# Two attentions with shorter lead-ins, norms worked by halves, and turning products of 64 rows

### What is the reference?

```python
h = _layernorm(x) * (1 + ca) + sa
x = x + ga * _L0_attn_ref(h, ...)          # causal, 16 heads of 8, ALiBi
h = _layernorm(x) * (1 + cb) + sb
x = x + gb * _L0_ffn_ref(h, ...)           # rmsnorm, top 2 of 8 experts, silu(W1 y) * (W2 y), W3
h = _layernorm(x) * (1 + ca) + sa
x = x + ga * _L1_attn_ref(h, ...)          # layernorm again, 8 heads of 16
h = _layernorm(x) * (1 + cb) + sb
x = x + gb * _L1_ffn_ref(h, ...)           # fp4 of input, weights and hidden; silu(gate) * up

# _L1_attn_ref, its end: rows of the result are eighths of the sequence, heads are summed away
att = jnp.einsum('bhst,bhtd->bhsd', p, v)
out = att.reshape(S, B, D, H).sum(axis=-1).reshape(B, S, D)
```

### What does the change do?

- The first product of the modulation (`MC`) comes ahead of the turning of the normalized input, with 14 zero products ahead of it; the turning has 4 and 2 zero products in place of 22 and 0. The scaling of the query weights stands between a norm's question and its answer.
- The norm ahead of the experts goes by halves; the mean square comes from ScalarE's `Square` with a sum; turned halves have a bank each; `y_low` is taken from PSUM. 26 zero products in place of 34.
- The norm ahead of the second attention goes by halves, the first half's moments before the second half of the last expert's sum is finished; 31 and 2 zero products in place of 38 and 0.
- Second attention: `places` is widened to 128 rows with zeros; one zero product in place of two before a score tile of the first set; three before the first `M` of each attention; `K` 1 is made earlier.
- `OT` of the second attention: 8 products over 64 rows and 64 columns by pairs, from two strided copies, in place of 32 over 128 rows. The second copy of the last group is VectorE's.
- Order at the end of both attentions: `full_tail` and `causal_tail`, below. The four zero products before the last `M` of the second attention are gone; four stand before its last `OT`.
- Last stage: the second half of the first quantization stands behind the last `PV`, and `XT` 0 behind the last `OT`; 20 and 4 zero products in place of 24 and 12; the last two blocks are quantized one after the other; the last product is parted in two (`DF`, `DN`).
- Buffers are laid over one another to make room for the new ones; `SUMS` is 3, not 4.

```diff
-        self.keep = {"HT": (22 if causal else 38) * BANK, "M": 4 * BANK, "KB": (5 if causal else 2) * BANK, "K": 2 * BANK, "Q": BANK,
-                     "S": [0] * self.tiles if causal else [2 * BANK, 0, 0, 0]}
+        self.copies = 1 if causal else 2
+        self.keep = {"MC": 14 * BANK, "HT": (4 if causal else 31) * BANK, "HT1": 2 * BANK, "M": (3 if causal else 0) * BANK, "OT": 4 * BANK, "KB": (2 if causal else 0) * BANK, "K": 2 * BANK, "Q": (1 if causal else 0) * BANK,
+                     "M0": 3 * BANK,
+                     "S": [0] * self.tiles if causal else [BANK, 0, 0, 0]}
...
-        order.append(("M", self.tiles - 1))
-        return order + self.merge(behind, self.second(self.tiles - 1))
+        return (self.causal_tail if self.causal else self.full_tail)(order, behind)
+
+    def full_tail(self, order, behind):
+        s, g = self.tiles - 1, self.groups - 1
+        turn = ("OT", g - 1)
+        if turn in order:
+            order.remove(turn)
+        else:
+            behind.remove(turn)
+        assert len(behind) == 4 and all(task[0] == "T" for task in behind)
+        after = self.second(s)
+        return order + [*behind[:2], ("M", s), *behind[2:], *after[:3], turn, *after[3:]]
+
+    def causal_tail(self, order, behind):
+        s, g, last = self.tiles - 1, self.groups - 1, len(self.units) - 1
+        turned = lambda u: [("T", s * self.per + i, u) for i in range(self.per)]
+        before = [task for task in behind if task[0] == "T"]
+        weigh = [task for task in behind if task[0] == "PV"]
+        first, middle, final = (turned(u) for u in range(last + 1))
+        return order + [*before, ("M", s), *first, middle[0], weigh[0], *middle[1:3], weigh[1], middle[3], final[0], weigh[2],
+                final[1], ("OT", g - 1), *final[2:], *[("PV", g, k) for k in range(TB)],
+                *[("OT", g, *half) for half in self.halves(g)]]
...
+    def residues(self, a):
+        return self.shared["pv"][2 * SPARE * a:2 * SPARE * (a + 1), :].rearrange("p (s r) -> p r s", r=8)
...
-                for a in range(2):
-                    out = bank[64 * a:64 * (a + 1), 0:16 * (dk + 1)].rearrange("p (t r c) -> p r t c", t=2, r=8)
-                    for r in range(8):
-                        last = nc.tensor.matmul(out[:, r], ot[:, r:S:8], w["heads"][:, r, a, :, :],
-                                                start=True, stop=True)
+                pairs = sh["pairs"][0:2 * SPARE, :, :, :]
+                out = bank[:, 0:16 * (dk + 1)].rearrange("p (t r c) -> p r t c", t=2, r=8)
+                for r in range(8):
+                    last = nc.tensor.matmul(out[:, r], pairs[:, r, :, :], w["heads"][0:2 * SPARE, r, :, :],
+                                            start=True, stop=True)
...
+                for a in range(1 if g == att.groups - 1 else 2):
+                    nc.scalar.activation(sh["pairs"][0:2 * SPARE, :, a, :], self.residues(a), ACT.Copy)\
+                        .then_inc(sem["ot_ready"], 1)
...
-        keep(pe, idle, 34 * BANK)
-        for t in range(TB):
-            pe.wait_ge(sem["yn_ready"], 1 + t // 2)
-            last = nc.tensor.transpose(self.misc[:, t * P:(t + 1) * P], self.yn[:, t, :], ident[:, :])
-        last.then_inc(sem["turned"], 1)
+        keep(pe, idle, 26 * BANK)
+        for n, half in enumerate(HALVES):
+            pe.wait_ge(sem["yn_ready"], n + 1)
+            for t in half:
+                last = nc.tensor.transpose(self.turned_bank(n)[:, t * P:(t + 1) * P], self.yn[:, t, :], ident[:, :])
+            last.then_inc(sem["turned"], 1)
...
         asked = []
-        for half in HALVES:
-            moments(nc, steps, self.stats[:, 1], self.mv[:, 1], lambda t: self.h[:, t, :], half)
...
+        for half, updated in zip(HALVES, w["x_updated"]):
+            updated.wait_read(dve)
+            moments(nc, steps, stats, mv, lambda t: X[:, t, :], half)
+            asked.append(w["rstd"].ask(mv[:, span(half), 1], 1e-5))
+        dve.wait_ge(w["mods_ready"], 2)
+        centred = [centre(nc, steps, self.h, X, mv, mods, half) for half in HALVES]
+        for half, n, step in zip(HALVES, asked, centred):
+            steps.wait(step)
+            w["rstd"].wait(dve, n)
+            shift(nc, self.h, rstd[:, 0], mods, half).then_inc(sem["h_ready"], 1)
...
-            rstd.wait(dve, rstd.ask(A.mv[:, :, 1], 1e-5))
+            asked = rstd.ask(A.mv[:, :, 1], 1e-5)
+            dve.wait_ge(loaded["first"], 16 * FIRST)
+            scale_queries(nc.vector, a, L0, "a")
+            rstd.wait(dve, asked)
...
-    a_tasks = L0.tasks(turned + [("MC", 0)] + halves + first(L0), between)
+    a_tasks = L0.tasks([("MC", 0)] + turned + halves + first(L0), between)
...
-    at = len(c_tasks) - 1 - c_tasks[::-1].index(("T", L1.heads - 1, len(L1.units) - 1))
-    c_tasks[at:at] = norm[0][sized:]
-    at = c_tasks.index(("OT", 1))
-    c_tasks[at:at] = [("XT", 0)]
-    c_tasks += [("GU", 0), *norm[1][0:2], ("GV", 0), norm[1][2], ("GU", 1), norm[1][3], ("GV", 1)]
+    at = c_tasks.index(("T", L1.heads - 1, len(L1.units) - 1)) + 1
+    c_tasks[at:at] = norm[0][sized:sized + 1]
+    at = c_tasks.index(("PV", L1.groups - 1, TB - 1)) + 1
+    c_tasks[at:at] = norm[0][sized + 1:]
+    c_tasks += [("XT", 0), ("GU", 0), *norm[1][0:2], ("GV", 0), norm[1][2], ("GU", 1), norm[1][3], ("GV", 1)]
...
-    second = [hidden[t][n] for n in range(Quantizer.STEPS) for t in (2, 3)]
-    c_tasks += [("GV", 3), ("TR", 0), ("TR", 1)] + second[:14] + [("DN", 0)] + second[14:]
-    c_tasks += [("TR", 2), ("TR", 3), ("DN", 1), ("X", 0), ("X", 1)]
+    one, two = hidden[2:]
+    c_tasks += [*one[:4], ("GV", 3), ("TR", 0), one[4], ("TR", 1), *two[:3], one[5], *two[3:5], *one[6:], ("DN", 0),
+                ("X", 0), ("TR", 2), ("DF", 1), *two[5:], ("TR", 3), ("DN", 1), ("X", 1)]
```

More of the change, by code:

```diff
@@ L24 @@
 BANDS = 3
-SUMS = 4
+SUMS = 3
 CONSTS = TB * BANDS + 3
@@ L201, in __init__, with done, wait, then @@
         self.engine, self.semaphore, self.n = engine, semaphore, 0
-    def then(self, instruction):
+    def done(self, instruction):
         self.n += 1
         instruction.then_inc(self.semaphore, 1)
-        self.engine.wait_ge(self.semaphore, self.n)
+        return self.n
+    def wait(self, n):
+        self.engine.wait_ge(self.semaphore, n)
+    def then(self, instruction):
+        self.wait(self.done(instruction))
 class Clock:
@@ L276, in modulated_norm, with shift @@
                                               ALU.subtract, ALU.mult)
-    steps.then(last)
-    rstds.wait(dve, asked)
+    return steps.done(last)
+def shift(nc, out, rstd, mods, blocks):
     for t in blocks:
@@ L282, in modulated_norm, with span @@
     return last
+def span(half):
+    return slice(half[0], half[-1] + 1)
 LOWEST = -3.0e38
@@ L399, in tensor @@
         dk = att.dk
+        if kind == "MP" and not att.causal and k[0] == att.tiles - 1:
+            slot = self.slot("M", *k)
+            slot.wait_free(pe)
+            sh["clock"].keep(pe, slot.bank, 3 * BANK)
         if kind in self.KINDS:
@@ L504, in tensor @@
             for h in range(4):
-                last = nc.tensor.matmul(pv[SPARE * h:SPARE * (h + 1), first:S], self.vaug[:, kb, 4 * g + h, :],
+                rows = SPARE * att.place_of_sums(h)
+                last = nc.tensor.matmul(pv[rows:rows + SPARE, first:S], self.vaug[:, kb, 4 * g + h, :],
                                         pt[:, g % 2, h, c:c + S - first], start=kb == 0, stop=kb == TB - 1)
@@ L793, in scalar @@
         nc, w, sem = self.nc, self.w, self.sem
[L794 to L798 removed]
+        for n, half in enumerate(HALVES):
+            act.wait_ge(sem["h_ready"], n + 1)
+            for t in half:
+                last = nc.scalar.activation(self.gh[:, t, :], self.h[:, t, :], ACT.Square,
+                                            accum_out=self.squares[:, t:t + 1])
+            last.then_inc(sem["squares_ready"], 1)
+        act.wait_ge(w["small_loaded"], 16 * w["SMALL"])
+        for out, ready in ((self.y_high, "y_high_ready"), (self.yT, "yT_ready")):
+            for n in range(len(HALVES)):
+                act.wait_ge(sem["turned" if out is self.y_high else "y_low_ready"], n + 1)
+                nc.scalar.activation(out[:, columns(n)], self.turned_bank(n)[:, columns(n)], ACT.Copy,
+                                     scale=w["rms"][:, 0:1]).then_inc(sem[ready], 1)
         for e in range(E):
@@ L823, in vector @@
         blocks = range(TB)
-        modulated_norm(nc, dve, steps, w["rstd"], self.h, X, self.stats[:, 0], self.mv[:, 0], self.rstd[:, 0], mods,
-                       blocks).then_inc(sem["h_ready"], 1)
-        dve.wait_ge(sem["h_ready"], 1)
+        stats, mv, rstd = self.stats, self.mv, self.rstd
         asked = []
-        for half in HALVES:
-            moments(nc, steps, self.stats[:, 1], self.mv[:, 1], lambda t: self.h[:, t, :], half)
[L832 to L835, removed]
+        for half, updated in zip(HALVES, w["x_updated"]):
```

(22 more changed lines are left out.)

209 lines of the change are left out of this document (128 added, 81 removed).

### What does the profiler show before the change?

The page is one execution under the profiler, slowest core; times in us unless marked ns, Lnnn a source line. Parts: engine busy times, 40 slices in busy tenths (PEclk is TensorE's granted clock), DMA queues, the critical chain, the costliest instruction groups (busy, mean ns, idle before and its releaser), DMA issues.

```text
span 239.6 us, 3601 instructions; the slowest of 8 cores (236.2 to 239.6 us)
## 1 busy us (share of the span) xinstructions
PE 219.6 (92%) x1182; PEld 138.7 (58%) x1182; DVE 155.3 (65%) x483; ACT 108.5 (45%) x205; POOL 52.8 (22%) x66
## 2 busy tenths in 40 slices
PE   7998789999796998999999998999899998989894
PEld 2544465556333546888888887454555474275453
DVE  2358677578651663987977774945967755317983
ACT  3466685677553313524332333055087543731330
POOL 7100383121332327592730001300000001001000
PEclk9999999999979799999999999999958997997999
DMA  5896015000000173000000000000000000000001
GB/s 127 215 310 168 3 15 228 3 0 1 3 0 0 28 175 110 0 4 0 0 0 3 0 0 3 0 1 0 1 3 0 0 3 0 0 0 3 0 0 45
DMA packets 7072, 8.70 MB, mean 36 GB/s; under 512 B 2399, under 2 KB 5407, under 8 KB 7054
## 3 DMA queue, kind: packets, MB, share of 16 engines
q1 hardware_dynamic: 6334, 7.68, 11.3%
q10 hardware_dynamic: 720, 0.79, 1.3%
HBM read 8.20 MB, written 0.26 MB: 35 GB/s over the span
## 4 chain that ended last, share of the span: by engine, by line
PE 78%; ACT 10%; DVE 8%; issue 3%; POOL 0%; DVEq 0%; ACTq 0%; POOLq 0%
PE banks L751 14%; PE banks L222 13%; PE banks L768 9%; PE banks L488 8%; PE banks L505 7%; PE banks L470 7%; PE banks L452 5%; PE banks L521 3%; ACT a_pt L583 2%; PE banks L474 2%; ACT head_keys L570 2%; PE banks L1022 2%; ACT c_pt L583 1%; PE banks L1025 1%; PE banks L1569 1%
## 5 line engine op out<-in xcount | busy, mean ns | idle before, releaser
L222 PE MATMUL banks<-zeros_bf 128*128 128x512 bf16 x169 | 44.7, 412 | 1.4 <-POOL zeros_bf L1382 1.4
L470 PE MATMUL banks<-head_keys,qs 128*128 128x512 f32 (+2 forms) x96 | 36.0, 413 | 0.7 <-issue 0.6
L488 PE MATMUL banks<-qs,head_keys 128*128 128x512 f32 (+2 forms) x96 | 33.0, 404 | 3.0 <-ACT a_pt L583 2.1
L638 DVE CUSTOM_DVE_ANT_0 sums<-banks,mask 128x256 bf16<-128x256 f32 (+2 forms) x64 | 28.3, 488 | 11.1 <-PE banks L470 10.4
L222 PEld LDWEIGHTS banks<-zeros_bf 128*128 128x128 bf16 x169 | 16.9, 105 | 22.6 <-issue 7.9
L488 PEld LDWEIGHTS banks<-qs,head_keys 128*128 128x128 f32 x96 | 17.0, 201 | 17.3 <-ACT a_pt L583 8.6
L583 ACT ACTIVATE a_pt<-banks 128x384 f32<-128x384 f32 (+1 forms) x48 | 23.6, 530 | 7.4 <-PE banks L488 7.1
L641 DVE TENSOR_REDUCE c_negmax<-banks 128x1 f32<-128x512 f32 x32 | 21.1, 687 | 7.3 <-PE banks L470 7.1
L809 ACT ACTIVATE moe_silu<-banks 128x512 f32<-128x512 f32 (+1 forms) x24 | 14.1, 595 | 24.3 <-PE banks L751 21.1
L470 PEld LDWEIGHTS banks<-head_keys,qs 128*128 128x128 f32 x96 | 17.8, 198 | 10.4 <-issue 7.9
L768 PEld LDWEIGHTS banks<-w,moe_hid 128*128 128x128 f32 (+1 forms) x192 | 22.6, 191 | 1.7 <-issue 0.9
(11 more groups left out here) (215 smaller groups left out, 319.5 us busy)
## 6 DMA issues: line engine op xcount, KB each, us to landing
w_raw<-in_W1T SPq DMA_DIRECT2D x2, 704.0 KB, 6.2
w_raw<-in_W2T SPq DMA_DIRECT2D x2, 704.0 KB, 9.2
w<-in_W3T SPq DMA_DIRECT2D x2, 512.0 KB, 11.4
wv_wide<-in_Wv SPq DMA_DIRECT2D x1, 512.0 KB, 6.1
bv_wide<-in_bv SPq DMA_DIRECT2D x1, 512.0 KB, 6.4
a_pt<-in_wmod ACTq DMA_DIRECT2D x1, 384.0 KB, 8.2
w<-in_W3T SPq DMA_DIRECT2D x1, 384.0 KB, 13.9
X<-in_x SPq DMA_DIRECT2D x1, 256.0 KB, 3.7
```

Of the source, the lines that this page charges most:

```text
L222: self.nc.tensor.matmul(bank[:, 0:n], self.zeros[:, 0:P], self.zeros[:, 0:n], start=True, stop=True)
L470: last = nc.tensor.matmul(bank[:, c:c + att.keys(q)], qs[:, s, q * P:(q + 1) * P], self.head_keys(h)[:, 0:att.keys(q)], start=True, stop=True)
L488: last = nc.tensor.matmul(bank[:, c:c + S - first], self.head_keys(h)[:, kb * P:(kb + 1) * P], qs[:, s, first:S], start=True, stop=True)
L638: last = nc.vector.tensor_tensor_reduce(sums, bank[:, c:c + keys], sh["mask"][:, S - keys:S], 1.0, LOWEST, ALU.add, ALU.max, top)
```

### How long did it take before?

| | before |
|---|---|
| time, median of 3 | 246.58 us (240.57 to 246.82) |
| profiled execution, its own time | 241.39 us |
| span of the slowest core | 239.6 us (cores 236.2 to 239.6) |
| TensorE busy | 219.6 us, 92%, 1182 products |
| of it zero products, L222 | 44.7 us, 169 products |
| VectorE busy | 155.3 us, 65% |
| ScalarE busy | 108.5 us, 45% |
| GpSimd busy | 52.8 us, 22% |
| chain that ended last | TensorE 78%, ScalarE 10%, VectorE 8% |

### Did it help?

The edit saved 6.1% of the run time.

The kernel after takes 227.29 us (median of five runs, 226.63 to 242.09), the kernel before 243.75 us (five runs, 240.57 to 246.82). The ratio of the two is 0.9394, with a 95% interval of 0.9281 to 0.9507: faster by 6%.

A forecast was written before the change was run, and what follows sets the result against it. TensorE's small products and zeros run while other engines' chains end were taken to lie on the path. Savings of 4.6, 2.2, 0.8, 1.2 and 0.8 made 9.6 us, less 1.0, from about 240.6 to 232 us; 8 in 10 between 227.5 and 239.

The forecast's parts named there:

- The first turn out of the way of the last maximum product: Second attention's end: that product can follow the last scores, 3.2 us sooner, of which the moved turn gives back 0.9.
- The second turn: Between last PV and feed-forward: 3.61 us become 0.9, 2.7 saved, less 0.4 for quantizing steps now following the PV.
- The norm ahead of the experts: Eight zero products fewer of 34 give 2.0 us, and the experts' 0.64 wait for y_low goes; taken as 2.2.
- The stated condition, that VectorE keeps pace: Norm ahead of the experts: the 2.0 us from fewer zeros holds only if VectorE's shorter chain keeps pace.
- The norm ahead of the second attention: Seven zero products fewer of 38 are 1.5 us; 0.8 taken, since the halves still follow one another on VectorE.
- The start: Kernel's start: the first hT waited for modcol; with the modulation's MC ahead, 1.2 us saved.
- The last stage: Kernel's end: the last 12 products (1.57 us) are parted and quantizing overlaps more, 0.8 us saved.
- 1.0 taken off: Whole kernel: 1.0 us taken back from the 9.6 for exponentials and maxima that then set the pace.
- The way to a slower end: Fewer zeros ahead of each attention lower TensorE's clock; about 14 us lost, ending at 245 us; slower: chance 0.03.

### Why was the prediction right, and where its steps missed?

The forecast was 232 us, with 227.5 to 239 as its range and 0.88 for faster by over 2%. It came faster, by 6.1% in the ratio; the median, 227.29 us, lies 0.2 under the low end of the range. The direction and most of the mechanism were right; the sum, 8.6 us, was some 5 too small against the 13.9 of the median core. That the range held to within 0.2 us owes more to its width than to the sum.

The main cause of the measured gain is that TensorE stands less time ahead of chains of other engines, filling with zero products, and spends less on small products, at eight places, with its real work unchanged. On the slowest cores it is busy 14.2 us less, 7.9 of it zero products, and idle as long as before (20.1 against 20.0 us). Every core does the same work, so the kernels were compared from one instruction to the next, each time by the fastest core, which has the clock at full but for the last stage: 13.1 us are saved up to the last stage's second turning and 0.4 lost behind it (12.15 at full clock against 11.77), 12.7 of the 13.9 us. The clock and the spread of the start make the rest. Three places make most of it. The last maximum product of the full attention comes 3.0 us sooner; with the turn put back ahead of it, in its new short form, 1.65 of these were lost again. The way from the causal attention's last maximum product to its output product is 3.2 us shorter; with the old order put back it grew by 1.3. The norm ahead of the experts is 2.7 us shorter; lowering its zeros from 34 to 26 in the kernel before gave nothing there (12.08 us either way) and brought a lower clock behind the wait, and the new chain with the old zeros gave 1.84; the fewer zeros gave their 0.82 only once the chain was shorter.

Step by step:

- The first turn out of the way of the last maximum product was taken as 3.2 us less 0.9 for the turn done later. Measured 3.0, and only 0.04 longer to the second turn at full clock; in half of the cores the clock falls there and takes back 1.5 to 3.1. This was the best of the steps.
- The second turn was taken as 0.9 us, since the diff shows 8 products where the profile had 32. The comparison was between unlike counts: the old code had 16 such products, and the profile has two records for each, so 32 became 16, in 1.97 us. The term came out as 1.6 saved, not 2.3. The time per record is what stayed: 3.61 / 32 is 113 ns, 1.97 / 16 is 123 ns, though the stationary operand has 64 rows for 128 (and 128 columns for 64). By the Trainium skill (TensorE: Matmul & The Clock Gate, "Wait — 56ns, not 53.3ns?") a floor per product, about 62 ns where the sequencer's microcode handles it, is what bounds small products; the estimate by that is 1.0 us for 16, and the trace has twice that, so the measurement decides. That the time went with the count agrees; the width was not tested, as the moved operand is 34 columns wide in both.
- The norm ahead of the experts was taken as 2.2 us: measured 2.7. Its two terms, 2.0 for eight zero products and 0.64 for a wait, add up to 2.6 and not to the 2.4 from which the 2.2 was rounded. The stated condition, that VectorE keeps pace, was met but for waits of 0.45 and 0.23 us. The norm ahead of the second attention was taken as 0.8: measured 0.7, but for another reason than stated: 0.46 of it came with fewer zeros alone, and the new chain under the old zeros gave nothing (16.24 us against 16.05).
- The start was taken as 1.2 us: measured 1.2.
- The last stage was taken as 0.8 us saved: it gained 0.5 up to its second turning and lost 1.4 behind it. This step failed. Twenty zeros in place of 24 left a wait of 1.53 us, where before had about 0.5; in the trace of after the granted clock fell to 0.50 behind it in all eight cores, and products of 0.76 us took 1.4. With six zeros more the wait was 0.23 us, none fell there, and the stretch came down from about 13.2 to 12.15 us. In four other variants of the kernel with this wait 16 of 28 cores fell, and those without any fall took 12.15 too. The 0.4 us above before's 11.77 are the new order of this stage, by what is left.
- Two gains were not in the sum at all. The causal attention's end (3.2 us) stood in the diff as a new order and was not priced. Of it 1.3 us are the order, about 0.4 is left for what else changed there (GpSimd masks the last group head by head, not four heads at once), and about 1.5 is the clock: in five of eight cores of before it stood at 0.50 in this stretch, in none of after, and without the new zeros ahead of the maximum product it fell again in five of eight. Yet the whole kernel without those zeros was no slower (median core 223.3 against 223.1 us): they cost 0.8 us themselves, and the cores that fell at 62 us did not fall at 190. The first sets of score tiles in both attentions gave 1.14 and 1.19 us. By the traces, in the causal attention of before a product of the modulation waits 1.54 us for ScalarE's keys and VectorE 1.55 us behind it, where after has 0.94 and none; in the second attention one zero product in place of two stands ahead of a score tile. Neither was tried by a run of its own, so these two causes are argued and not shown. Instead of these 5.5 us the sum had 1.0 taken off.
- The way to a slower end was a lower clock where zeros were taken away. Falls came, but at 190 us and in the last stage rather than ahead of the attentions. Before had them too, at other places (all eight cores behind the second turn, from 211 to 215 us on, and each of them at least once before that), and its mean granted clock was the lower, 0.973 against 0.986 in the median core. In after they cost 0.9 to 3.7 us in a core (over 11.3 us to the second turn and 12.15 to the last addition), not 14. The Trainium skill says (same page, "What's actually happening") that an idle array is gated to half its clock and activity releases it; the falls to 0.50, the 1.2 GHz level, behind waits agree with that, though the same wait of 1.53 us had a fall behind it in 24 of 36 cores only.

### What carries over to other kernels?

Filler products and the chain they cover are one thing: shorten the chain first, then cut the fillers to it, and leave them just long enough that the wait ahead of real work stays short (here no core of eight lost the clock behind 0.23 us, and 24 of 36 did behind 1.53). Then look at where the falls go: keeping the clock at one place may only move the fall to the next. Price each reordering in the diff, one by one, from the stretch that it touches; count the same thing on both sides, calls or records. When the program's time is that of the slowest of eight cores and varies with the clock, cut the traces of all cores at the same instructions: the stretches repeat within 0.05 us where the total moves by several.

### What did the runs show of the hardware beyond this?

- In cores that are not disturbed, a stretch takes one of a few lengths, which differ by what the clock did in it: from the last maximum product of the full attention to its second turn 11.3, 12.9 or 14.4 us (four, two and two cores), in the same kernel and the same execution.
- A product under a fall costs up to twice its time (0.76 and 1.38 us in the last stage), a stretch only part of that: core 0 of the kernel before had the clock at 0.50 from 65.0 to 68.4 us, and the causal attention's end took 15.88 us in it against 14.35 at full clock.
- A core that fell at about 62 us did not fall at 190 in that execution, and the other way round in two of the three that had not. This is one trace, and no cause is shown; in the kernel before one core fell at both places, at 65 and at 198 us.
- The granted clock of 0.81 does not take all cores of a die here: in a variant with the full attention's old order cores 2, 3, 4 and 5 had it from about 88 us, 0, 1, 6 and 7 stayed at 1.00. The Trainium skill has it take the whole die once three of its cores run dense products (TensorE: Matmul & The Clock Gate, "Seeing it yourself"); this trace differs.
